# Opening of an eight-core transformer block: scale parts on ScalarE's DMA queue, second zeros copy on other rows, opening orders of four engines rewritten

**Profiler page.** The page is one execution under the profiler, slowest core; times in us unless marked ns, Lnnn a source line. Parts: engine busy times, 40 slices in busy tenths (PEclk is TensorE's granted clock), DMA queues, the critical chain, the costliest instruction groups (busy, mean ns, idle before and its releaser), DMA issues.

```text
span 139.0 us, 2727 instructions; the slowest of 8 cores (135.9 to 139.0 us)
## 1 busy us (share of the span) xinstructions
PE 131.9 (95%) x1036; PEld 109.5 (79%) x1036; DVE 90.1 (65%) x197; ACT 61.4 (44%) x126; POOL 54.1 (39%) x60
## 2 busy tenths in 40 slices
PE   7894999999999999999999999999999999999992
PEld 2453789979999999999996799867574588899991
DVE  6996857969999987875534846998934822041212
ACT  4265522545684754543156396765572121112200
POOL 8103532969997675764471094142200000000000
PEclk9999689999999999999999999999999999999999
DMA  4949874168754964315817980000000000000002
GB/s 105 184 83 213 164 176 74 40 136 185 212 137 108 170 120 121 92 47 101 304 26 174 211 262 2 0 5 0 5 5 0 0 0 0 5 0 0 0 0 75
DMA packets 6951, 12.30 MB, mean 89 GB/s; under 512 B 927, under 2 KB 2687, under 8 KB 6915
## 3 DMA queue, kind: packets, MB, share of 16 engines
q1 hardware_dynamic: 5795, 9.18, 28.0%
q0 software_dynamic: 864, 2.82, 9.4%
q10 hardware_dynamic: 280, 0.14, 0.4%
HBM read 11.63 MB, written 0.62 MB: 88 GB/s over the span
## 4 chain that ended last, share of the span: by engine, by line
PE 86%; DMA 5%; SPq 5%; ACT 1%; DVE 1%; issue 1%
PE bank L1201 19%; PE bank L1542 11%; PE bank L1225 10%; PE bank L1208 6%; PE bank L1570 6%; DMA sz_sp<-parts 5%; PE bank L1437 4%; PE bank L1169 3%; PE bank L1395 3%; PE bank L1349 3%; PE bank L1446 3%; PE bank L1415 3%; PE bank L1243 2%; SPq L399 2%; PE bank L1215 2%; PE bank L1179 2%
## 5 line engine op out<-in xcount | busy, mean ns | idle before, releaser
L1201 PE MATMUL bank<-xt,w_gu 128*128 128x256 f32 (+1 forms) x216 | 28.4, 282 | 0.0
L1201 PEld LDWEIGHTS bank<-xt,w_gu 128*128 128x128 f32 (+1 forms) x216 | 27.6, 187 | 0.5
L480 POOL TENSOR_TENSOR raw_d<-raw_d,zd 128x512 int32<-128x512 int32 (+1 forms) x11 | 15.1, 1375 | 12.0 <-DVE raw_d L853 11.6
L1225 PE MATMUL bank<-w_d,hs 128*128 128x512 f32 (+1 forms) x66 | 16.9, 394 | 0.2 <-DVE hs L876 0.2
L1542 PE MATMUL bank<-w_gu,xt 128*128 128x512 f32 (+1 forms) x72 | 16.4, 375 | 0.3 <-ACT xt L730 0.3
L484 POOL TENSOR_TENSOR w_d<-wf,w_d 128x512 fp32r<-128x512 f32 (+1 forms) x11 | 14.3, 1301 | 4.4 <-ACT w_d L602 4.3
L1542 PEld LDWEIGHTS bank<-w_gu,xt 128*128 128x128 f32 x72 | 13.0, 188 | 2.4 <-issue 0.5
L1225 PEld LDWEIGHTS bank<-w_d,hs 128*128 128x128 f32 (+1 forms) x66 | 11.7, 188 | 2.6 <-ACT hs L614 0.6
L841 DVE TENSOR_TENSOR bank<-raw,bank 128x512 f32<-128x512 uint8 (+1 forms) x18 | 11.5, 675 | 2.7 <-PE bank L1169 2.7
L492 POOL DMA_INDIRECT zd<-down_zero_rows,gdi x11 | 10.7, 970 | 5.4 <-issue 4.7
L593 ACT CAST w_gu<-bank 128x512 fp32r<-128x512 f32 (+1 forms) x18 | 10.2, 575 | 5.2 <-DVE bank L841 5.1
(11 more groups left out here) (163 smaller groups left out, 233.7 us busy)
## 6 DMA issues: line engine op xcount, KB each, us to landing
raw_d<-qw_d SPq DMA_DIRECT2D x10, 256.0 KB, 3.8
qp<-query_onehots SPq DMA_DIRECT2D x2, 576.0 KB
w_at<-w_qkv SPq DMA_DIRECT2D x1, 1088.0 KB, 8.7
w_out<-w_o SPq DMA_DIRECT2D x1, 1024.0 KB, 9.7
x<-x SPq DMA_DIRECT2D x2, 256.0 KB, 3.9
raw<-qw_gu SPq DMA_DIRECT2D x2, 256.0 KB, 7.4
raw<-qw_gu SPq DMA_DIRECT2D x2, 240.0 KB, 5.3
raw<-qw_gu SPq DMA_DIRECT2D x2, 128.0 KB, 4.5
```

The costliest lines, as they stand in the source:

```text
L480: nc.gpsimd.tensor_tensor(q, q, zd[0:jw(j), j % NR, :], ALU.subtract).then_inc(d_q, 1)
L1201: nc.tensor.matmul(out, w_gu[:, j, a, k, g, 0:jw(j)], xt[:, b, k, :], start=(i == 0 and k == 0), stop=False)
L1225: ins = nc.tensor.matmul(acc[n][:, :], hs[0:jw(j), j % 3, a, n * P:(n + 1) * P], w_d[0:jw(j), j, b, :], start=False, stop=(j == NJ - 1 and ...
```

**Starting point.**

| | before |
|---|---|
| time, median of 3 runs | 140.44 us (138.53 to 140.59) |
| profiled execution, its time | 140.77 us |
| span of its slowest core (core 3) | 139.0 us |
| spans of all cores | 135.9 to 139.0 us |
| PE busy | 131.9 us (95%) |
| DVE busy | 90.1 us (65%) |
| ACT busy | 61.4 us (44%) |
| POOL busy | 54.1 us (39%) |
| DMA | 12.30 MB, mean 89 GB/s |

**Computes.**

```python
def _dequant(qw, qz, sc, g_idx):
    """W[i,j] = sc[g[i],j] * (wq[i,j] - (zq[g[i],j] + 1))"""
    ...
    return sc[g_idx] * (wq - zq[g_idx])
w_gu = _dequant(qweight_gu, ...)                  # 512 x 2752
inter = einsum('bsh,hf->bsf', x, w_gu)
gate, up = (inter[..., :1376], inter[..., 1376:])
h = silu(gate) * up
w_d = _dequant(qweight_down, ...)                 # 1376 x 512
return einsum('bsf,fh->bsh', h, w_d)

x = x + 0.5 * ffn(layernorm(x))                   # x is (4, 256, 512)
x = x + attn(layernorm(x))
x = x + 0.5 * ffn(layernorm(x))
```

**Patch.** Scale parts 0 and 1 are sent by ScalarE's DMA queue right after they are made; SP keeps the three zeros copies. The second copy of the zeros' high part lies from row 40 on (was 32), is sent directly after the first copy, and the group sums have 44 rows (were 36). SP sends the unpacked down zeros to DRAM behind the raw loads of the down words and of the third chunk of gate and up words (was ahead of them). VectorE makes the scale and zero parts first, then the selectors' one-hots; the layer norm's moments come ahead of the down one-hots; the down zeros and the group one-hots come behind the first two `gu_scale`; `xt_low` comes ahead of `gu_scale(2)`. ScalarE does the layer norm's root ahead of the down selectors' copies, and `sd_p` behind the transposed tokens. TensorE has 10, 7 and 0 idle matmuls at the three places where it had 8, 4 and 10; it spreads the first scales ahead of the first transposes, and runs the first half tile of gate and up ahead of `spread_scales(4)`.

```diff
--- before.py
+++ after.py
@@ -22,7 +22,8 @@
 PART = 32
 
 GROUPS = 4
-ZROWS = PART + GROUPS
+AGAIN = PART + 8
+ZROWS = AGAIN + GROUPS
 
 
 Q_CONST = 48
@@ -378,6 +379,11 @@
 
         TAIL = jw(NJ - 1)
 
+        def spread_rows(row, a):
+
+            dst = sz3_sp[row:row + G_GU, :, :].bitcast(F32).rearrange("g u (j n) -> g (u j) n", n=CW)
+            return dst, parts[:, a, :].bitcast(F32)
+
         @block.sync
         def _(sp_):
             def load_raw(n):
@@ -393,11 +399,6 @@
                 src = bass.AP(qw_d.tensor, j * (P // 8) * D, [[D, jw(j) // 8], [0, 8], [1, D]])
                 sp_.dma_start(raw_d[0:jw(j), j % NR, :], src).then_inc(raw_d_in[j % NR], 16)
 
-            def spread_rows(row, a, done):
-
-                dst = sz3_sp[row:row + G_GU, :, :].rearrange("g u (j n) -> g (u j) n", n=CW)
-                sp_.dma_start(dst.bitcast(F32), parts[:, a, :].bitcast(F32)).then_inc(done, 16)
-
             def query_constants(n):
 
                 rows = qp[:, n, :, :, :].rearrange("p u h q -> p (u h q)").bitcast(F32)
@@ -412,21 +413,17 @@
             load_raw(0)
             load_raw(1)
             sp_.wait_ge(sz_zero, 1)
-            sp_.wait_ge(s_hi, 1)
-            spread_rows(2 * PART, 0, s_ok)
-            sp_.wait_ge(s_ready, 1)
-            spread_rows(2 * PART + G_GU, 1, s_ok)
             sp_.wait_ge(sz_hi, 1)
-            spread_rows(0, 2, sz_ok)
+            sp_.dma_start(*spread_rows(0, 2)).then_inc(sz_ok, 16)
+            sp_.dma_start(*spread_rows(AGAIN, 2)).then_inc(sz_ok, 16)
             sp_.wait_ge(sz_ready, 1)
-            spread_rows(G_GU, 3, sz_ok)
-            spread_rows(PART, 2, sz_ok)
-            sp_.wait_ge(zd_ok, 1)
-            sp_.dma_start(bass.AP(z_rows_dram.tensor, 0, [[D // 8, 8 * G_D], [1, D // 8]]), zdi[:, :]).then_inc(zd_out, 16)
+            sp_.dma_start(*spread_rows(G_GU, 3)).then_inc(sz_ok, 16)
             load_raw_d(0)
             load_raw_d(1)
             load_raw_d(2)
             load_raw(2)
+            sp_.wait_ge(zd_ok, 1)
+            sp_.dma_start(bass.AP(z_rows_dram.tensor, 0, [[D // 8, 8 * G_D], [1, D // 8]]), zdi[:, :]).then_inc(zd_out, 16)
             for j in range(NR, NJ):
                 load_raw_d(j)
                 if j == NR:
@@ -556,17 +553,20 @@
                 dma(sd_raw[PART * n:PART * n + G_D, :], sc_d, sd_in)
             act.wait_ge(bulk_in, 16)
             nc.scalar.copy(parts[:, 0, :], bulk[:, WORDS:WORDS + CW].bitcast(F32)).then_inc(s_hi, 1)
+            act.wait_ge(sz_zero, 1)
+            act.wait_ge(s_hi, 1)
+            dma(*spread_rows(2 * PART, 0), s_ok)
+            act.wait_ge(s_ready, 1)
+            dma(*spread_rows(2 * PART + G_GU, 1), s_ok)
             act.wait_ge(sz_f, 1)
             nc.scalar.copy(parts[:, 2, :], zi[:, :]).then_inc(sz_hi, 1)
             act.wait_ge(sel_t, 1)
             nc.scalar.copy(sel_gu_all[:, :, :].rearrange("r k n -> r (k n)"), gate_ps[0:FULL, :]).then_inc(sel_ok, 1)
+            root(1, slice(0, 2))
             act.wait_ge(sel_d_t, 1)
             nc.scalar.copy(sel_d[:, 0:4 * P], scale_d_ps[0:FULL, :]).then_inc(sel_d_ok, 1)
             act.wait_ge(sel_d_t, 2)
             nc.scalar.copy(sel_d[:, 4 * P:8 * P], scale_ps[2][0:FULL, :]).then_inc(sel_d_ok, 1)
-            root(1, slice(0, 2))
-            act.wait_ge(sd_in, 32)
-            nc.scalar.copy(sd_p[:, :], sd_raw[:, :]).then_inc(sd_hi, 1)
             act.wait_ge(sel_d_t, 3)
             nc.scalar.copy(sel_d[:, 8 * P:F], gate_ps[0:FULL, 0:F - 8 * P]).then_inc(sel_d_ok, 1)
 
@@ -617,6 +617,8 @@
             xt_copy(1)
             xt_high(0)
             xt_high(1)
+            act.wait_ge(sd_in, 32)
+            nc.scalar.copy(sd_p[:, :], sd_raw[:, :]).then_inc(sd_hi, 1)
             nc.scalar.activation(warm[:, 2:3], warm[:, 0:1], ACT.Silu)
             gu_high(2)
             act.wait_ge(xs_ok, 1)
@@ -880,7 +882,19 @@
             nc.vector.memset(sz3_sp[:, :, :].rearrange("r g n -> r (g n)").bitcast(BF16), 0.0).then_inc(sz_zero, 1)
 
 
+            s_flat = bulk[:, WORDS:WORDS + CW].bitcast(F32)
+            dve.wait_ge(bulk_in, 16)
+            dve.wait_ge(s_hi, 1)
+            nc.vector.tensor_tensor(parts[:, 1, :], s_flat, parts[:, 0, :].bitcast(F32), ALU.subtract).then_inc(s_ready, 1)
             dve.wait_ge(cp_in, 16)
+            for e in range(2):
+                st.did(nc.vector.tensor_scalar(zb[:, e, :], bulk[:, 0:WORDS], 4 * e, cp[0:CR, C_LOW:C_LOW + 1],
+                                               ALU.logical_shift_right, ALU.bitwise_and))
+            st.wait()
+            nc.vector.scalar_tensor_tensor(out=zi[:, :].rearrange("p (b e) -> p b e", e=2),
+                                           in0=zb[:, :, :].bitcast(U8).rearrange("p e b -> p b e"), scalar=1.0,
+                                           in1=s_flat.rearrange("p (b e) -> p b e", e=2),
+                                           op0=ALU.add, op1=ALU.mult).then_inc(sz_f, 1)
             st.did(nc.vector.tensor_copy(gcl[:, :], cp[:, C_GI:C_GI + KT + NJ]))
             st.wait()
             kinds = ((slice(0, KT), G_GU), (slice(KT, KT + NJ), G_D))
@@ -897,29 +911,24 @@
             nc.vector.tensor_tensor(onehot_s[:, :, SP_ROWS], codes[:, 0:2 * G_GU].unsqueeze(1).to_broadcast([P, KT, 2 * G_GU]),
                                     gcl[:, 0:KT].unsqueeze(2).to_broadcast([P, KT, 2 * G_GU]), ALU.is_equal).then_inc(sel_hot, 1)
             ten = cp[:, C_TEN:C_TEN + G_D].bitcast(F32)
-            dve.wait_ge(bulk_in, 16)
-            for e in range(2):
-                st.did(nc.vector.tensor_scalar(zb[:, e, :], bulk[:, 0:WORDS], 4 * e, cp[0:CR, C_LOW:C_LOW + 1],
-                                               ALU.logical_shift_right, ALU.bitwise_and))
-            s_flat = bulk[:, WORDS:WORDS + CW].bitcast(F32)
-            dve.wait_ge(s_hi, 1)
-            nc.vector.tensor_tensor(parts[:, 1, :], s_flat, parts[:, 0, :].bitcast(F32), ALU.subtract).then_inc(s_ready, 1)
-            st.wait()
-            nc.vector.scalar_tensor_tensor(out=zi[:, :].rearrange("p (b e) -> p b e", e=2),
-                                           in0=zb[:, :, :].bitcast(U8).rearrange("p e b -> p b e"), scalar=1.0,
-                                           in1=s_flat.rearrange("p (b e) -> p b e", e=2),
-                                           op0=ALU.add, op1=ALU.mult).then_inc(sz_f, 1)
+            dve.wait_ge(x_in_s[0], 16)
+            moments(0, x[:, 0, :])
+            dve.wait_ge(x_in_s[1], 16)
+            moments(1, x[:, 1, :])
+
+            newton = rstd_of_root(1)
+            next(newton)
             for n in range(2):
                 nc.vector.tensor_tensor(onehot_d[:, :, PART * n:PART * n + G_D], ten.unsqueeze(1).to_broadcast([P, NJ, G_D]),
                                         gcl[:, KT:KT + NJ].unsqueeze(2).to_broadcast([P, NJ, G_D]), ALU.is_equal)\
                     .then_inc(sel_d_hot, 1)
-            dve.wait_ge(x_in_s[0], 16)
-            moments(0, x[:, 0, :])
-            dve.wait_ge(x_in_s[1], 16)
-            moments(1, x[:, 1, :])
-
-            newton = rstd_of_root(1)
-            next(newton)
+            for _ in newton:
+                pass
+            xn_tile(0)
+            xn_tile(1)
+            unpack_words(0)
+            gu_scale(0)
+            gu_scale(1)
             dve.wait_ge(zdw_in, 16)
             for e in range(2):
                 st.did(nc.vector.tensor_scalar(zdb[:, e, :], zdw[:, :], 4 * e, cp[0:8 * G_D, C_LOW:C_LOW + 1],
@@ -930,18 +939,11 @@
                                   zdb[:, :, :].bitcast(U8).rearrange("p e b -> p b e")).then_inc(zd_ok, 1)
             nc.vector.tensor_tensor(onehot[:, :, :], codes.unsqueeze(1).to_broadcast([P, KT, ZROWS]),
                                     gcl[:, 0:KT].unsqueeze(2).to_broadcast([P, KT, ZROWS]), ALU.is_equal).then_inc(hot_ok, 1)
-            for _ in newton:
-                pass
-            xn_tile(0)
-            xn_tile(1)
-            unpack_words(0)
-            gu_scale(0)
-            gu_scale(1)
             unpack_words(1)
+            xt_low(0)
+            xt_low(1)
             gu_scale(2)
             gu_scale(3)
-            xt_low(0)
-            xt_low(1)
             gu_scale(4)
             gu_scale(5)
             gu_low(4)
@@ -1251,31 +1253,30 @@
                 ins.then_inc(sel_d_t, 1)
 
             pe.wait_ge(idle_ok, 1)
-            stay_warm(8)
+            stay_warm(10)
             pe.wait_ge(cp_in, 16)
             pe.wait_ge(sel_hot, 1)
             for k in range(KT):
                 ins = nc.tensor.transpose(gate_ps[0:FULL, k * P:(k + 1) * P], onehot_s[:, k, :], ident)
             ins.then_inc(sel_t, 1)
-            stay_warm(4)
+            stay_warm(7)
             pe.wait_ge(sel_d_hot, 2)
             down_selectors(0)
             down_selectors(1)
             pe.wait_ge(sel_ok, 1)
             down_selectors(2)
-            stay_warm(10)
-            transposes(0)
             for u in range(2):
```

(15 more changed lines are left out.)

**Forecast.** TensorE, 95% busy, was taken to bound the kernel: 140.4 less 1.0 (earlier group sums on an undisturbed core) less 1.0 (clock kept on the slowest core) gave 138.4 us, expected between 136.6 and 140.4.

**Outcome.** The edit cost 2.1% of the run time.

The changed kernel took 142.94 us (median of 4 runs, 142.01 to 143.68) against 140.34 us before (4 runs): a ratio of 1.0214, 95% interval 1.0155 to 1.0273. It is slower by 2.1%; 138.4 us had been forecast.

The account below looks back on a forecast made before the run.

Parts of the forecast that it names:

- TensorE bounds the kernel, and the opening is worth what it moves the dense stretch: Whole kernel: TensorE 95% busy, hardly waiting from about 14 us; gain is the dense stretch's earlier start plus clock given back.
- The clock: somewhat under even odds that it stays up on all eight, worth 1.0 us of gain: TensorE's opening: waits filled but ten idle matmuls dropped; under even odds all eight cores keep clock, 1.0 of 2.4 us.
- The scale parts, on a queue of their own and issued 0.7 us earlier, no longer stand behind the raw words: Opening, first spread of scales: it waited for both parts until 11.05 us; own queue, some 0.7 us earlier, avoids raw words.
- The zeros copies: issued 1.1 us earlier, landed near 12 us: Opening, fourth spread: waited until 14.18 us; three copies on SP's queue, about 1.1 us earlier, two transfers shorter, landing near 12.
- The first half tile starts 2 us earlier, the group sums 1.0 us: Opening of gate and up: first half tile about 2 us earlier; group sums near 16.7 instead of 17.68 us.
- An undisturbed core ends 1.0 us earlier: Whole span of an undisturbed core: 1.0 us counted from group sums starting near 16.7 instead of 17.68 us.
- The late down zeros as the way to a slower end: Down phase: zeros behind 1.3 MB raw loads, gathers near 23 us, VectorE stalls, clock lost: 141.8 us; slower by over 2% 0.07.

**Why the prediction was wrong.**

**The main cause.** The change took away the ten idle matmuls that had filled TensorE's wait between the down selectors (transposes of the one-hots that pick the down scales) and the first real work, the spread of the first scales. On the slowest core TensorE then sat empty for 1.65 us, until the scale parts landed at 11.45 us, and from 11.4 to 20.4 us its granted clock was 0.50, that is 1.2 of 2.4 GHz. That core ended at 141.8 us, a core that kept its clock at 136.7. Its third tile started at 28.29 us, on the slowest core of before at 25.66: this is 2.6 of the 2.8 us between their ends. Six of eight cores lost clock, and in all four runs the slowest was one that had lost it. With ten idle matmuls put back in that wait and all else as changed, no core lost clock and the ratio to the kernel before fell from 1.0214 to 1.0013. With the down zeros early in both, the same ten idle matmuls took the ratio from 1.0157 to 1.0014. In the kernel before, the three new counts of idle matmuls alone (10, 7 and 0 for 8, 4 and 10) took the clock from all eight cores in every run, at a ratio of 1.0072. The Trainium skill (TensorE: Matmul & The Clock Gate, section "HAM oscillation — how this bites in real kernels") describes the same pattern, a DMA wait ahead of matmuls after which they start at half rate; this case's traces agree, with 0.50 after a wait of 1.65 us.

**TensorE bounds the kernel, and the opening is worth what it moves the dense stretch.** Right for the slowest core, and it worked against the forecast: what the half clock cost in the opening was passed on to the end.

**The clock: somewhat under even odds that it stays up on all eight, worth 1.0 us of gain.** This is the step that failed, and by its sign. It took the new order for one that fills TensorE's waits. For the wait for the zeros copies that was so: 1.22 us on the slowest core before, 0.6 us at most on any core after. But the new order opened another. The down selectors moved from 6.3 to 8.4 us, but the wait that counts is the one behind them, and the scale parts did not come early enough to close it. Since the slowest core sets the time, the question was not whether one core might be saved, but how many of eight would fall and for how long: 19 of 32 against about three in eight before, and the slowest for some 10 us (11.4 to about 21.5). A sound sum would have laid TensorE's new order out between 8 and 12 us: selectors until 9.8, then nothing until the scale parts (used from 11.05 us before), where before there were 2.3 us of idle matmuls.

**The scale parts, on a queue of their own and issued 0.7 us earlier, no longer stand behind the raw words.** Failed. They were issued from 3.9 to 4.0 us, 0.7 to 1.0 us earlier than before (4.8). Yet over the eight cores of each profile the first spread of scales started at 10.10 to 11.47 us, where before it was 10.48 to 11.42: the median moved by 0.3 us, and on core 3, the slowest, it came later, at 11.45 for 11.26. Core 0 waited for the parts until 10.87 us, where it had used them at 10.76 before. So leaving the raw words' queue gained nothing to be seen. The Trainium skill (DMA: Bandwidth & Descriptors, section "Issuing engines are not separate DMA queues") says that transfers from different engines run on the same 16 DMA engines and interleave; the trace agrees. With the ten idle matmuls in the wait, the parts on SP's queue and on ScalarE's gave the same time (0.9996 and 1.0013).

**The zeros copies: issued 1.1 us earlier, landed near 12 us.** Too early. The last of the three was issued at 7.2 to 7.4 us instead of 7.6 to 7.7, and on the four cores where TensorE still waited for them the wait ended at 12.48 to 13.30 us.

**The first half tile starts 2 us earlier, the group sums 1.0 us.** Too large. On a core that kept its clock (core 1) the first half tile started 1.24 us earlier than on the one of before that the sum used (12.93 against 14.17), and one spread of scales had only moved behind it. The group sums came 0.7 us earlier, 0.5 against the same core of before (17.49), and so did the third tile's gate matmuls (22.73 against 23.24).

**An undisturbed core ends 1.0 us earlier.** Failed: 136.7 us against 136.5 on core 1. The lead of 0.5 us was gone by the first down matmuls, at 28.95 against 29.00. On core 5 they came at 29.19 against 28.86, although its lead at the third tile was 0.6 us. On both, VectorE's subtractions for the low fp32r part of the activations h took 0.99 to 1.48 us instead of 0.42 while GpSimd worked. With the down zeros early again, and no idle matmuls, none was stretched, and a core that kept its clock went from the third tile at 22.65 to the first down matmuls at 28.43 us, 5.8 us as before the change. Still such cores ended at 136.3 us (median of 17), where those of the kernel before on the same chip had 136.1 (median of 20): even this lead is not seen in the end.

**The late down zeros as the way to a slower end.** Named with 141.8 us and put down as unlikely. Half right: the trouble with them was a second one, a collision of GpSimd with VectorE and not a late gather alone. That its 141.8 us lies near the measured time is luck: the cores lost their clock in TensorE's empty wait, and did so with early zeros too (15 of 32). With ten idle matmuls, all cores at full clock, 18 of 72 ended at 138.7 us or later with late zeros, and none of 32 with early zeros, on another chip. Its share of the time is not resolved: with ten idle matmuls the ratios are 1.0013 with late and 1.0014 with early zeros, without them 1.0214 and 1.0157, and the intervals overlap by far.

**What stays open.** Why a core falls and its neighbour does not: in the changed kernel core 1 was empty for 0.99 us and kept its clock, core 3 for 1.65 us and lost it, but core 7 lost it with 0.74 us and 0.58 us more at 12.7, and the busy time around the waits also differs. Why cores of the same mean clock ended 1.2 us later in the changed kernel than in the kernel before with the new counts. And where the rest goes once the clock holds. Cores at full clock ended at 136.3 us without the ten idle matmuls and at 137.5 with them, the down zeros early in both: a price of up to 1.2 us, more than the new orders' lead of 0.5 (part of it may be that without them only the early cores keep their clock). In the new orders VectorE also waits for raw down words, 0.4 to 1.2 us on six of eight cores of the changed kernel and on none of before; in a variant such a wait took 4.28 us, TensorE lost its clock behind it, and the core ended at 141.4 us. No run separates this. A smaller filling that ends when the parts land was not found; five were too few.

**What to carry to other kernels.**

When an order is rewritten, lay out what TensorE does in each wait before its dense stretch, on the core whose data land last: an empty 1.65 us cost more than all the re-ordering gained. Matmuls with no result are part of the schedule, and where they stand counts, not how many there are (17 in the new kernel against 22, but none in the wait that mattered). On eight cores ask what the slowest will do; and when an engine's input is delayed, ask whom it will then run beside.

**What the runs showed of the hardware.**

- VectorE's tensor-tensor subtraction of 128x256 with both inputs in SBUF takes 0.42 us alone, and 3.15, 3.17 and 3.34 us when GpSimd runs a gather and two subtractions with no gap. It did not get in between two GpSimd operations, but ended about 0.3 us after the last (29.99 against 29.70 us). The Trainium skill (SBUF — State Buffer, section "Who interferes with whom") says that a VectorE instruction with two SBUF inputs contends with a GpSimd instruction that reads SBUF; the trace agrees, and shows the block lasting over more than one.
- A 0.50 clock outlasts full work: on the slowest core TensorE was busy without a gap from 11.45 us, and the granted clock was 0.50 until about 21.5 us (0.50 in every window to 20.4, 0.84 from 20.4 to 24).
- The clock can be lost later in the block as well: with 1.82 us of nothing ahead of 38.68 us TensorE was granted 0.76 from 38.7 to 40 us and 0.65 from 40 to 44, after 1.00 in all windows before.
